# One PSUM bank instead of three for the gate projection, and the LayerNorm sums of eight heads moved into the scan loop, in a fused attention and FFN layer

## The chip, the cores and the metric

The kernel runs as one program on all 8 NeuronCores of a Trainium2 chip (two dies of four cores). The batch of 4 sequences of 2048 tokens is cut by sequence and by half, so that each core has 1024 tokens and computes the whole layer for them, with all the weights. The metric is device time in microseconds of the slowest core. A profile is one execution, recorded on its slowest core.

## The reference

What matters of it here, with D = 2048, 16 heads of 128, and `_ln` for the LayerNorm without weights:

```python
def attn(x, Wq, Wv, Wg, Wo, beta, ln_g, ln_b):
    q = (x @ Wq).reshape(B, S, H, Dh)
    v = (x @ Wv).reshape(B, S, H, Dh)
    lam = sigmoid(beta)                       # one per head
    states[t] = lam * states[t - 1] + v[t]    # scan over the tokens
    y = (q * states).reshape(B, S, D)
    y = _ln(y) * ln_g + ln_b                  # over all 2048 columns
    y = y * silu(x @ Wg)
    return y @ Wo

x = _ln(x + attn(x, ...))
x = _ln(x + ffn(x))       # silu(x @ Wgate) * (x @ Wup), then @ Wdown, inner width 8192
```

## The kernel before, in words

The order of the work is written out by hand in Python loops. Each small function under `@blk.tensor`, `@blk.vector`, `@blk.scalar`, `@blk.gpsimd` or `@blk.sync` becomes a block on the queue of TensorE, VectorE (DVE), ScalarE (ACT), GpSimd (POOL) or the DMA queue of SyncE. An engine works through its blocks in the order in which the program emits them, and each block waits on counters of the other engines (`sT`, `sV`, `sS`, `sP`). `wtb(t, bank)` lets TensorE wait until the last reader of a PSUM bank is through: `bank_r[bank]` holds engine and count of that reader. `p[0]` to `p[6]` are the seven float32 PSUM banks of 128 x 512.

The activations stay transposed on the chip: `tbuf` holds x (features on partitions, 1024 tokens), `qbuf` holds q and later y, `bbuf` the gates, `vbuf` the values (tokens on partitions). A weight panel is 256 columns wide and 1 MB in float32; GpSimd asks for it by DMA, which also casts it to bf16.

1. Q projection (L329), 32 groups of 16 matmuls 128x512.
2. The state carried in from the first half of the sequence (L361 to L405), then the V projection (L451) and its carry (L429, L493).
3. The scan stage, in which the change lies. Two loops run over `hg` (2 head groups of 8 heads) and `ci` (8 chunks of 128 tokens): 16 slots. In each slot TensorE first does 8 small scan matmuls 128x128 (L590) into banks 2 and 3 or 4 and 5; DVE turns them into states (L620, with the last state of the chunk before) and multiplies them into `qbuf` (L636). Then `emit_g_group()` is called twice. It is one gate group: 16 matmuls 128x512 of x @ Wg (L549) into a bank of `gbanks = [0, 1, 6]`, used in turn, and on ACT one Silu (L564) of this bank into `bbuf`. With 8 panels, 2 tiles and 2 halves of the tokens there are 32 groups, two for each slot. So a group waits for the Silu of the third group before it.
4. The sums for the LayerNorm over y, which has features on partitions: for each of the 16 heads DVE squares `qbuf` into one of the two halves of `sqscr` (L656, 128x1024), and TensorE adds up y and its square over the partitions by four matmuls with a column of ones (L668, L672; result 1x512 each): y into bank 0 and 1, squares into bank 2 and 3, one bank for each half of the tokens. DVE may write a half of `sqscr` when the sums of the head two before are done.
5. The statistics on single rows (L692 to L714), their broadcast by TensorE (L722, L723), and on DVE four passes for each of 32 tiles (L746 to L755): normalise, scale, multiply by the gate.
6. Output projection (L927) with eviction on DVE (L941), residual and second LayerNorm (L784 to L846), transposes (L873).
7. FFN: gate and up (L1111, L1142), Silu (L1129), product (L1162), down (L1205) with accumulation on DVE (L1221), and the third LayerNorm.

The lines that say which bank a gate group takes and who frees it:

```python
gbanks = [0, 1, 6]
...
        bk = gbanks[ggrp % 3]
...
            wtb(t, bk)
...
        bank_r[bk] = ("S", cnt["S"])
```

Of the kernel before, what the change touches and what calls it, by code (L numbers as in the profile page):

```python
# [9 lines left out]
AF = mybir.ActivationFunctionType  # L10
ALU = mybir.AluOpType
# [27 lines left out]
def build_program(c: Cfg):  # L39
# [78 lines left out]
    def tick(inst, e, k=1):  # L118
        inst.then_inc(semmap[e], k)
        cnt[e] += k  # L120
        return cnt[e]
# [388 lines left out]
    if c.stop == "V":  # L510
        return dbg_finish()

    Ggroups = [(pi, dtl, n2) for pi in range(NPAN) for dtl in range(NDT)
               for n2 in range(NN2)]
    mil_pool_scan = {}
    gbanks = [0, 1, 6]
    ggrp_idx = [0]

    @blk.gpsimd
# [6 lines left out]
    def emit_g_group():  # L526
        ggrp = ggrp_idx[0]
        if ggrp >= len(Ggroups):
            return
        ggrp_idx[0] += 1  # L530
        pi, dtl, n2 = Ggroups[ggrp]
        dt = pi * NDT + dtl
        slot = pi % 2
        bk = gbanks[ggrp % 3]
        first_of_panel = (dtl == 0 and n2 == 0)
        if first_of_panel and pi >= 2:
            @blk.gpsimd
            def _(g, pi=pi, slot=slot):
                g.wait_ge(sT, mil[("gpdone", pi - 2)])
                mil[("wgp", pi)] = panel_dma(g, "g", pi, slot)  # L540

        @blk.tensor
        def _(t, pi=pi, slot=slot, dtl=dtl, n2=n2, bk=bk, ggrp=ggrp,
              first_of_panel=first_of_panel):
            if first_of_panel:
                dwait(t, mil[("wgp", pi)])
            wtb(t, bk)
            for k in range(KT):
                inst = t.matmul(  # L549
                    p[bk][:, 0:NT],  # L550
                    warena[:, slot * WSL + k * PW + dtl * 128:
                           slot * WSL + k * PW + (dtl + 1) * 128],
                    tbuf[:, k * TOK + n2 * NT: k * TOK + (n2 + 1) * NT],
                    start=(k == 0), stop=(k == KT - 1))
            mil[("gmm", ggrp)] = tick(inst, "T")
            bank_w[bk] = ("T", cnt["T"])
            if dtl == NDT - 1 and n2 == NN2 - 1:
                mil[("gpdone", pi)] = cnt["T"]

        @blk.scalar  # L560
        def _(sc, dt=dt, n2=n2, bk=bk, ggrp=ggrp):
            sc.wait_ge(sT, mil[("gmm", ggrp)])

            inst = sc.activation(  # L564
                bbuf[:, dt * TOK + n2 * NT: dt * TOK + (n2 + 1) * NT],
                p[bk][:, 0:NT], AF.Silu)
            mil[("gsil", ggrp)] = tick(inst, "S")
        bank_r[bk] = ("S", cnt["S"])

    for hg in range(NHG):  # L570
        for ci in range(NCH):
            par = ci % 2
            bks = (2, 3) if par == 0 else (4, 5)

            @blk.tensor
            def _(t, hg=hg, ci=ci, bks=bks):
                if hg == 0 and ci == 0:
                    t.wait_ge(sV, mil["v_done"])
                    t.wait_ge(sV, mil["carry0_done"])
                if hg == 0 and ci < 2:  # L580
                    for b in bks:
                        wtb(t, b)
                if ci >= 2:
                    t.wait_ge(sV, mil[("sdve", hg, ci - 2)])
                elif hg > 0:
                    t.wait_ge(sV, mil[("sdve", hg - 1, NCH - 2 + ci)])
                for hl in range(HG):
                    h = hg * HG + hl
                    bk = bks[hl // 4]
                    inst = t.matmul(  # L590
                        p[bk][:, (hl % 4) * 128:(hl % 4 + 1) * 128],
                        vbuf[:, ci * D + h * 128: ci * D + (h + 1) * 128],
                        decay[:, h * 128:(h + 1) * 128],
                        start=True, stop=True)
                mil[("smm", hg, ci)] = tick(inst, "T")
                for b in bks:
                    bank_w[b] = ("T", cnt["T"])

            @blk.vector
            def _(v, hg=hg, ci=ci, par=par, bks=bks):  # L600
                v.wait_ge(sT, mil[("smm", hg, ci)])
                if ci > 0:
                    v.wait_ge(sV, mil[("sdve", hg, ci - 1)])
                elif hg > 0:
                    v.wait_ge(sV, mil[("sdve", hg - 1, NCH - 1)])
                if (hg, ci - 2) in mil_pool_scan:
                    v.wait_ge(sV, mil_pool_scan[(hg, ci - 2)])
                elif hg > 0 and ci < 2:
                    v.wait_ge(sV, mil_pool_scan[(hg - 1, NCH - 2 + ci)])
                for hl in range(HG):  # L610
                    h = hg * HG + hl
                    bk = bks[hl // 4]
                    st_sl = states[:, (par * HG + hl) * 128:
                                   (par * HG + hl + 1) * 128]
                    if ci == 0:
                        car = carry0[:, h:h + 1]
                    else:
                        car = states[:, ((1 - par) * HG + hl) * 128 + 127:
                                     ((1 - par) * HG + hl) * 128 + 128]
                    inst = v.scalar_tensor_tensor(  # L620
                        st_sl, wpow[:, h * 128:(h + 1) * 128], car,
                        p[bk][:, (hl % 4) * 128:(hl % 4 + 1) * 128],
                        ALU.mult, ALU.add)
                tick(inst, "V")
                mil[("sdve", hg, ci)] = cnt["V"]
                for b in bks:
                    bank_r[b] = ("V", cnt["V"])
                v.wait_ge(sV, cnt["V"])
                if hg == 0 and ci == 0:
                    v.wait_ge(sV, mil["q_done"])  # L630
                for hl in range(HG):
                    h = hg * HG + hl
                    st_sl = states[:, (par * HG + hl) * 128:
                                   (par * HG + hl + 1) * 128]
                    ysl = qbuf[:, h * TOK + ci * 128: h * TOK + (ci + 1) * 128]
                    inst = v.tensor_mul(ysl, ysl, st_sl)  # L636
                mil_pool_scan[(hg, ci)] = tick(inst, "V")

            emit_g_group()
            emit_g_group()  # L640
    while ggrp_idx[0] < len(Ggroups):
        emit_g_group()
    mil["y_done"] = mil_pool_scan[(NHG - 1, NCH - 1)]
# [1 line left out]
    if c.stop == "SCAN":  # L645
        return dbg_finish()

    for h in range(H):
        @blk.vector
        def _(v, h=h):  # L650
            if h == 0:
                v.wait_ge(sV, mil["y_done"])
            if h >= 2:
                v.wait_ge(sT, mil[("l1mm", h - 2)])
            ysl = qbuf[:, h * TOK:(h + 1) * TOK]
            inst = v.scalar_tensor_tensor(  # L656
                sqscr[:, (h % 2) * TOK:(h % 2) * TOK + TOK],
                ysl, 1.0, ysl, ALU.mult, ALU.mult)
            mil[("l1sq", h)] = tick(inst, "V")

        @blk.tensor
        def _(t, h=h):
            t.wait_ge(sV, mil[("l1sq", h)])
            if h == 0:
                for b in range(4):
                    wtb(t, b)
            for n2 in range(NN2):
                t.matmul(p[n2][0:1, 0:NT], onesb_c[:, 0:1],  # L668
                         qbuf[:, h * TOK + n2 * NT: h * TOK + (n2 + 1) * NT],
                         start=(h == 0), stop=(h == H - 1),  # L670
                         skip_group_check=True)
                inst = t.matmul(  # L672
                    p[2 + n2][0:1, 0:NT], onesb_c[:, 0:1],
                    sqscr[:, (h % 2) * TOK + n2 * NT:
                          (h % 2) * TOK + (n2 + 1) * NT],
                    start=(h == 0), stop=(h == H - 1), skip_group_check=True)
            mil[("l1mm", h)] = tick(inst, "T")
    mil["l1mm_done"] = cnt["T"]
    for b in range(4):
        bank_w[b] = ("T", mil["l1mm_done"])  # L680

    for n2 in range(NN2):
        mu = sscr[0:1, n2 * NT:(n2 + 1) * NT]
# [5 lines left out]
        def _(v, n2=n2, mu=mu, var=var, rs=rs):  # L689
            v.wait_ge(sT, mil["l1mm_done"])  # L690
            v.wait_ge(sV, cnt["V"])
            tick(v.tensor_scalar_mul(mu, p[n2][0:1, 0:NT], 1.0 / D), "V")  # L692
            v.wait_ge(sV, cnt["V"])
            tick(v.tensor_scalar_mul(var, p[2 + n2][0:1, 0:NT], 1.0 / D), "V")
            v.wait_ge(sV, cnt["V"])
            tick(v.tensor_mul(rs, mu, mu), "V")
            v.wait_ge(sV, cnt["V"])
            mil[("l1var", n2)] = tick(v.tensor_sub(var, var, rs), "V")
        bank_r[n2] = ("V", cnt["V"])
        bank_r[2 + n2] = ("V", cnt["V"])  # L700

        @blk.scalar
        def _(sc, n2=n2, var=var, rs=rs):
# [638 lines left out]
```

## Time and profile before

| what | us |
|---|---|
| median of 2 runs | 2259.03 |
| the two runs | 2256.6 and 2261.46 |
| the profiled execution, its own time | 2262.36 |
| its span on core 5, the slowest, from first to last instruction | 2260.7 |
| spans of the eight cores | 2245.8 to 2260.7 |

The profile gives busy time for each engine: PE is TensorE's matmuls, PEld its weight loads, which run beside them; DVE, ACT and POOL are VectorE, ScalarE and GpSimd. A row of the timeline merges instructions of one line: its first number is the start, its second the stretch from the first start to the last end. Square brackets at its end give the idle time of the engine before it, and who ended it. PEclk is the clock granted to TensorE as a share of full speed: 1.00 is 2.4 GHz, 0.50 is 1.2 GHz. A matmul of 512 columns has a length of some 0.38 us, but the next one starts 0.216 us after it: they overlap.

### The profile page before, as it was taken

To read this page: it belongs to the slowest core of one execution; us is meant where nothing else is said; L and a number is where in the kernel's file an instruction comes from. 1 tells how busy PE (TensorE), PEld (TensorE's weight loads), DVE (VectorE), ACT (ScalarE), POOL (GpSimd) and SP (SyncE) were. 2 spreads that over 40 slices of the span, in tenths; PEclk is the share of its full clock that TensorE was granted. 3 is DMA by queue.
4 is the path that set the end of the run, shared out by engine and by line. 5 is a ranking of instruction groups with operands and counts; after the bars stand their busy time and mean duration, and the time that the engine had idled before them with its cause. 6 is when DMAs were issued, how large, how long until landed. Compare 5 with 4: busy or idle time off the path is not lost.

```text
span 2260.7 us, 24978 instructions; the slowest of 8 cores (2245.8 to 2260.7 us)
## 1 busy us (share of the span) xinstructions
PE 1914.0 (85%) x9770; PEld 959.7 (42%) x9770; DVE 561.0 (25%) x1223; ACT 343.1 (15%) x402; POOL 109.8 (5%) x229
## 2 busy tenths in 40 slices
PE   2898999921776469999999999999999999997752
PEld 1347864300554334444444444444444444443321
DVE  1222234578324530000111111111110111111146
ACT  1000015300001102222111112112112112110001
POOL 1000000000000000000000000000000000000000
PEclk9999999955878769999999999999999999999876
DMA  9652344430042034446444434435435435423232
GB/s 135 107 93 38 58 68 68 70 74 0 1 77 91 21 54 77 75 75 112 73 77 75 78 72 86 80 59 93 75 56 93 75 56 96 79 42 64 38 75 112
DMA packets 33459, 161.01 MB, mean 71 GB/s; under 512 B 3652, under 2 KB 3652, under 8 KB 23108
## 3 DMA queue, kind: packets, MB, share of 16 engines
q0 software_dynamic: 30752, 142.62, 36.8%
q1 hardware_dynamic: 2020, 12.60, 1.7%
q10 hardware_dynamic: 576, 4.19, 0.4%
q8 instruction: 84, 1.38, 0.2%
q14 instruction: 27, 0.22, 0.0%
HBM read 293.62 MB, written 8.39 MB: 134 GB/s over the span
## 4 chain that ended last, share of the span: by engine, by line
PE 79%; DVE 10%; DMA 6%; issue 3%; ACT 1%; DVEq 0%; POOL 0%; ACTq 0%; POOLq 0%
PE p L1111 20%; PE p L1142 20%; PE p L1205 18%; PE p L451 5%; PE p L927 5%; PE p L549 5%; PE p L329 4%; DMA warena<-wd_t 2%; DMA warena<-wq 1%; DMA tbuf<-x_t 1%; DMA warena<-wo 1%; DVE sqscr L746 1%; DVE sqscr L748 1%; DVE qbuf L755 1%; DVE sqscr L980 1%
## 5 line engine op out<-in xcount | busy, mean ns | idle before, releaser
L1111 PE MATMUL p<-tbuf,warena 128*128 128x512 bf16 x2048 | 465.6, 381 | 8.2 <-DMA warena<-wgu_t 8.2
L1142 PE MATMUL p<-tbuf,warena 128*128 128x512 bf16 x2048 | 462.9, 379 | 0.0
L1129 ACT ACT_TABLE_LOAD x128 | 164.2, 1283 | 1016.7 <-PE p L1111 1016.7
L1111 PEld LDWEIGHTS p<-tbuf,warena 128*128 128x128 bf16 x2048 | 200.9, 98 | 252.1 <-issue 12.5
L1142 PEld LDWEIGHTS p<-tbuf,warena 128*128 128x128 bf16 x2048 | 200.4, 98 | 241.7
L1205 PE MATMUL p<-warena,vbuf 128*128 128x512 bf16 x1024 | 239.6, 398 | 62.3 <-DMA warena<-wd_t 38.4
L927 PE MATMUL p<-warena,qbuf 128*128 128x256 bf16 x1024 | 155.6, 304 | 134.6 <-DVE bbuf L941 78.0
L1205 PE MATMUL p<-warena,qbuf 128*128 128x512 bf16 x1024 | 222.3, 379 | 0.0
L1205 PEld LDWEIGHTS p<-warena,vbuf 128*128 128x128 bf16 x1024 | 103.0, 101 | 198.2 <-issue 88.8
L927 PEld LDWEIGHTS p<-warena,qbuf 128*128 128x128 bf16 x1024 | 109.4, 107 | 182.2 <-issue 148.8
L1221 DVE TENSOR_TENSOR bbuf<-bbuf,p 128x512 bf16<-128x512 bf16 x128 | 88.0, 687 | 382.4 <-PE p L1205 382.4
L1205 PEld LDWEIGHTS p<-warena,qbuf 128*128 128x128 bf16 x1024 | 100.2, 98 | 120.8
L329 PE MATMUL p<-tbuf,warena 128*128 128x512 bf16 x512 | 114.3, 387 | 42.4 <-DMA warena<-wq 38.7
L1162 DVE TENSOR_TENSOR qbuf<-sscr,p 128x512 bf16<-128x512 f32 x64 | 44.1, 688 | 408.5 <-PE p L1142 408.5
L1162 DVE TENSOR_TENSOR vbuf<-sscr,p 128x512 bf16<-128x512 f32 x64 | 44.0, 688 | 398.9 <-PE p L1142 398.9
L1071 POOL DMA_DIRECT2D warena<-wgu_t x128 | 67.7, 534 | 971.9 <-PE p L1142 799.8
L549 PE MATMUL p<-tbuf,warena 128*128 128x512 bf16 x512 | 114.8, 383 | 0.0
L451 PE MATMUL p<-warena,tbuf 128*128 128x256 bf16 x1024 | 113.7, 273 | 0.0
L451 PEld LDWEIGHTS p<-warena,tbuf 128*128 128x128 bf16 x1024 | 99.8, 98 | 13.6 <-issue 2.0
L329 PEld LDWEIGHTS p<-tbuf,warena 128*128 128x128 bf16 x512 | 50.6, 99 | 105.7 <-issue 48.0
L564 ACT ACT_TABLE_LOAD x32 | 41.1, 1283 | 316.3 <-PE p L549 316.3
L1129 ACT ACTIVATE sscr<-p 128x512 f32<-128x512 f32 x128 | 76.4, 597 | 1.4
(119 smaller groups left out, 683.0 us busy)
## 6 DMA issues: line engine op xcount, KB each, us to landing
warena<-wgu_t POOLq DMA_DIRECT2D x128, 512.0 KB, 8.1
warena<-wd_t POOLq DMA_DIRECT2D x32, 1024.0 KB, 14.7
warena<-wq POOLq DMA_DIRECT2D x8, 1024.0 KB, 9.9
warena<-wv POOLq DMA_DIRECT2D x8, 1024.0 KB, 10.4
warena<-wg POOLq DMA_DIRECT2D x8, 1024.0 KB, 10.4
warena<-wo POOLq DMA_DIRECT2D x8, 1024.0 KB, 18.7
sscr<-x_loc SPq DMA_DIRECT2D x8, 1024.0 KB, 5.9
tbuf<-x_t POOLq DMA_DIRECT2D x1, 4096.0 KB, 30.7
```

The costliest lines, as they stand in the source:

```text
L329: inst = t.matmul(p[bk][:, 0:NT], warena[:, slot * WSL + k * PW + dtl * 128: slot * WSL + k * PW + (dtl + 1) * 128], tbuf[:, k * TOK + n2 ...
L451: inst = t.matmul(p[bk][:, 0:PW], tbuf[:, k * TOK + ci * 128: k * TOK + (ci + 1) * 128], warena[:, slot * WSL + k * PW: slot * WSL + (k + ...
L549: inst = t.matmul(p[bk][:, 0:NT], warena[:, slot * WSL + k * PW + dtl * 128: slot * WSL + k * PW + (dtl + 1) * 128], tbuf[:, k * TOK + n2 ...
L564: inst = sc.activation(bbuf[:, dt * TOK + n2 * NT: dt * TOK + (n2 + 1) * NT], p[bk][:, 0:NT], AF.Silu)
L927: inst = t.matmul(p[bk][:, 0:PW], qbuf[:, k * TOK + ci * 128: k * TOK + (ci + 1) * 128], warena[:, pl * WSL + k * PW: pl * WSL + (k + 1) * ...
L1071: return dtick(g.dma_start(AP(warena, slot * GUSL, [[WARENA, 128], [1, GUSL]]), AP(wgu_t.tensor, pj * 128 * GUSL, [[GUSL, 128], [1, GUSL]] ...
L1111: inst = t.matmul(p[gbk][:, 0:NT], warena[:, (j % 2) * GUSL + k * OPW + ot * 128: (j % 2) * GUSL + k * OPW + (ot + 1) * 128], tbuf[:, k * ...
L1129: inst = sc.activation(sscr[:, SIL_OFF + (gg % 2) * NT: SIL_OFF + (gg % 2 + 1) * NT], p[gbk][:, 0:NT], AF.Silu)
L1142: inst = t.matmul(p[ubk][:, 0:NT], warena[:, (2 + j % 2) * GUSL + k * OPW + ot * 128: (2 + j % 2) * GUSL + k * OPW + (ot + 1) * 128], tbuf ...
L1162: inst = v.tensor_mul(buf[:, off + ot * TOK + n2 * NT: off + ot * TOK + (n2 + 1) * NT], sscr[:, SIL_OFF + (gg % 2) * NT: SIL_OFF + (gg % 2 ...
L1205: inst = t.matmul(p[bk][:, 0:512], buf[:, off + ot * TOK + ci * 128: off + ot * TOK + (ci + 1) * 128], warena[:, WD_OFF + sub * WDSL + klo ...
L1221: inst = v.tensor_add(asl, asl, p[bk][:, 0:512])
```

## The change

Three things are edited.

- `gbanks` becomes `[0]`: all gate groups write bank 0, and each waits for the Silu of the group just before it.
- The squares of the sums move from DVE (`scalar_tensor_tensor`) to ACT (`activation` with Square), and the sums use two banks in place of four: y goes to `p[1]`, squares to `p[6]`, with the two halves of the tokens on partition 0 and partition 32 of the same bank.
- Squares and sums are in a function `emit_l1sums(h)`. For heads 0 to 7 it is called in the second head group of the scan stage, once a slot, after the two gate groups; for heads 8 to 15 after the stage, as before.

The statistics rows then read `p[1]` and `p[6]` at partition 0 or 32. The broadcast matmuls still write banks 0 to 3.

```diff
+    def emit_l1sums(h):
+        @blk.scalar
+        def _(sc, h=h):
+            if h < HG and NHG > 1:
+                sc.wait_ge(sV, mil_pool_scan[(0, NCH - 1)])
+            elif h == HG * (NHG - 1) or (NHG == 1 and h == 0):
+                sc.wait_ge(sV, mil["y_done"])
+            if h >= 2:
+                sc.wait_ge(sT, mil[("l1mm", h - 2)])
+            inst = sc.activation(sqscr[:, (h % 2) * TOK:(h % 2) * TOK + TOK],
+                                 qbuf[:, h * TOK:(h + 1) * TOK], AF.Square)
+            mil[("l1sq", h)] = tick(inst, "S")
+
+        @blk.tensor
+        def _(t, h=h):
+            t.wait_ge(sS, mil[("l1sq", h)])
+            if h == 0:
+                wtb(t, 1)
+                wtb(t, 6)
+            for n2 in range(NN2):
+                t.matmul(p[1][n2 * 32:n2 * 32 + 1, 0:NT], onesb_c[:, 0:1],
+                         qbuf[:, h * TOK + n2 * NT: h * TOK + (n2 + 1) * NT],
+                         start=(h == 0), stop=(h == H - 1),
+                         skip_group_check=True)
+                inst = t.matmul(
+                    p[6][n2 * 32:n2 * 32 + 1, 0:NT], onesb_c[:, 0:1],
+                    sqscr[:, (h % 2) * TOK + n2 * NT:
+                          (h % 2) * TOK + (n2 + 1) * NT],
+                    start=(h == 0), stop=(h == H - 1), skip_group_check=True)
+            mil[("l1mm", h)] = tick(inst, "T")
+
...
-    gbanks = [0, 1, 6]
+    gbanks = [0]
...
-        bk = gbanks[ggrp % 3]
+        bk = gbanks[0]
...
             emit_g_group()
             emit_g_group()
+            if NHG > 1 and hg == NHG - 1 and ci < min(HG, NCH):
+                emit_l1sums(ci)
...
-            inst = v.scalar_tensor_tensor(
-                sqscr[:, (h % 2) * TOK:(h % 2) * TOK + TOK],
-                ysl, 1.0, ysl, ALU.mult, ALU.mult)
...
+    for h in range(min(HG, NCH) if NHG > 1 else 0, H):
+        emit_l1sums(h)
```

What moves on TensorE, in the second slot of the second head group, from its first gate group to the scan matmuls of the next slot. The names are the tiles written and read: `p2` is a bank of the scan, `sT`, `sV`, `sS` are the counters of TensorE, DVE and ACT. Before:

```order
L549 MATMUL p0<-tbuf,warena 128x512 [waits sS]
L549 MATMUL p0<-tbuf,warena 128x512 x15
L542 UNCONDITIONAL_BRANCH
L549 MATMUL p1<-tbuf,warena 128x512 [waits sS]
L549 MATMUL p1<-tbuf,warena 128x512 x15
L575 UNCONDITIONAL_BRANCH
L590 MATMUL p2<-decay,vbuf 128x128 [waits sV]
```

And the same slot after the change:

```order
L580 MATMUL p0<-tbuf,warena 128x512 [waits sS]
L580 MATMUL p0<-tbuf,warena 128x512 x15
L573 UNCONDITIONAL_BRANCH
L580 MATMUL p0<-tbuf,warena 128x512 [waits sS]
L580 MATMUL p0<-tbuf,warena 128x512 x15
L526 UNCONDITIONAL_BRANCH
L533 MATMUL p1<-qbuf,onesb_c 1x512 [waits sS]
L537 MATMUL p6<-sqscr,onesb_c 1x512
L533 MATMUL p1<-qbuf,onesb_c 1x512
L537 MATMUL p6<-sqscr,onesb_c 1x512
L606 UNCONDITIONAL_BRANCH
L621 MATMUL p2<-decay,vbuf 128x128 [waits sV]
```

Both gate groups now write p0, and four sum matmuls that wait for ACT stand between this slot and the scan matmuls of the next one. In the first head group the slots look the same without the four sum matmuls.

On ACT, from a gate group of the second head group on (L514, L560 and L591 are jumps from block to block). Before:

```order
L564 ACTIVATE bbuf<-p0 128x512 [waits sT]
L560 UNCONDITIONAL_BRANCH
L564 ACTIVATE bbuf<-p1 128x512 [waits sT]
L560 UNCONDITIONAL_BRANCH
L564 ACTIVATE bbuf<-p6 128x512 [waits sT]
```

And after the change:

```order
L595 ACTIVATE bbuf<-p0 128x512 [waits sT]
L591 UNCONDITIONAL_BRANCH
L595 ACTIVATE bbuf<-p0 128x512 [waits sT]
L514 UNCONDITIONAL_BRANCH
L522 ACTIVATE sqscr<-qbuf 128x1024 [waits sV,sT]
L591 UNCONDITIONAL_BRANCH
L595 ACTIVATE bbuf<-p0 128x512 [waits sT]
```

A Square of 1024 elements stands behind every second Silu, in a block of its own.

## Rows read from the trace of the kernel before

**Rows 1.** The page's head and busy times, share of the span and instructions

```profile
span 2260.7 us, 24978 instructions; the slowest of 8 cores (2245.8 to 2260.7 us)
PE 1914.0 (85%) x9770; PEld 959.7 (42%) x9770; DVE 561.0 (25%) x1223; ACT 343.1 (15%) x402; POOL 109.8 (5%) x229
```

**Rows 2.** Stretches: busy time of each engine, granted clock, DMA share, GB/s

```profile
core 5: us, PE busy (x) PEld busy (x) DVE busy (x) ACT busy (x) POOL busy (x), PEclk, DMA share, GB/s
316.00:437.00 121.00, 119.36 (x640) 57.44 (x638) 55.64 (x258) 59.83 (x64) 4.28 (x9) 0.99 0.34 53
437.00:458.00 21.00, 16.21 (x64) 4.51 (x64) 16.96 (x15) 0.33 (x1) 1.01 (x2) 1.00 0.98 149
458.00:485.00 27.00, 7.87 (x9) 2.42 (x9) 16.44 (x18) 4.01 (x4) 0.00 (x0) 0.54 0.32 69
```

**Rows 3.** Groups by line: count | busy us, mean ns | idle before, releaser

```profile
L549 PE MATMUL p<-tbuf,warena 128*128 128x512 bf16 x512 | 114.8, 383 | 0.0
...
L564 ACT ACT_TABLE_LOAD x32 | 41.1, 1283 | 316.3 <-PE p L549 316.3
...
L564 ACT ACTIVATE bbuf<-p 128x512 bf16<-128x512 f32 x32 | 19.1, 597 | 0.4
L656 DVE SCALAR_TENSOR_TENSOR sqscr<-qbuf 128x1024 bf16<-128x1024 bf16 x16 | 18.9, 1223 | 5.2 <-PE p L672 4.2
```

**Rows 4.** Timeline of TensorE, one slot of the scan stage: start, length, what

```profile
324.89 0.61 PE L590 MATMUL p<-decay,vbuf 128*128 128x128 bf16 x8
325.34 7.07 PE L549 MATMUL p<-tbuf,warena 128*128 128x512 bf16 x32
332.25 0.61 PE L590 MATMUL p<-decay,vbuf 128*128 128x128 bf16 x8
```

**Rows 5.** Timeline, from the last gate groups to the first sum

```profile
428.29 7.07 PE L549 MATMUL p<-tbuf,warena 128*128 128x512 bf16 x32
...
435.44 1.28 ACT L564 ACT_TABLE_LOAD   x1 [1.56 <-PE p L549]
...
436.73 0.60 ACT L564 ACTIVATE bbuf<-p 128x512 bf16<-128x512 f32 x1
...
437.72 0.38 PE L668 MATMUL p<-qbuf,onesb_c 128*1 128x512 bf16 x1 [2.36 <-ACT bbuf L564]
```

**Rows 6.** Timeline, the last head's sums and the first statistics row

```profile
456.37 0.38 PE L668 MATMUL p<-qbuf,onesb_c 128*1 128x512 bf16 x1
...
457.01 0.38 PE L672 MATMUL p<-sqscr,onesb_c 128*1 128x512 bf16 x1
457.57 0.68 DVE L692 TENSOR_SCALAR sscr<-p 1x512 f32<-1x512 f32 x1 [1.35 <-PE p L672]
```

**Rows 7.** ACT at other sizes: groups by line, then the timeline of one Sqrt

```profile
L265 ACT ACTIVATE decay<-sscr 128x128 bf16<-128x128 f32 x16 | 4.7, 294 | 0.0
...
L293 ACT ACTIVATE sscr<-sscr 128x16 f32<-128x16 f32 x8 | 1.0, 200 | 0.0
...
460.68 1.28 ACT L706 ACT_TABLE_LOAD   x1 [23.35 <-DVE sscr L698]
461.98 0.72 ACT L706 ACTIVATE sscr<-sscr,epsc 1x512 f32<-1x512 f32 x1
```

**Rows 8.** Output projection behind its gaps (timeline), V projection warm (chain of waits)

```profile
692.10 8.92 PE L927 MATMUL p<-warena,qbuf 128*128 128x256 bf16 x64 [4.52 <-DVE bbuf L941]
...
720.24 10.01 PE L927 MATMUL p<-warena,qbuf 128*128 128x256 bf16 x64 [5.05 <-DVE bbuf L941]
...
750.47 8.92 PE L927 MATMUL p<-warena,qbuf 128*128 128x256 bf16 x64 [5.45 <-DVE bbuf L941]
...
202.25 14.08 PE p L451 x128
```

**Rows 9.** Short stretches of TensorE: length, PE busy, granted clock, DMA share, GB/s

```profile
436.00:438.00 2.00, 0.28 (x2) 1.00 0.32 41
...
691.50:692.00 0.50, 0.00 (x0) 1.00 0.05 16
692.00:692.50 0.50, 0.40 (x3) 0.50 0.00 0
```

More of the change, by code:

```diff
@@ L646, in build_program @@
         return dbg_finish()
[L648 to L655, printed above, removed]
-            inst = v.scalar_tensor_tensor(
-                sqscr[:, (h % 2) * TOK:(h % 2) * TOK + TOK],
-                ysl, 1.0, ysl, ALU.mult, ALU.mult)
[L659 to L677, printed above, removed]
+    for h in range(min(HG, NCH) if NHG > 1 else 0, H):
+        emit_l1sums(h)
     mil["l1mm_done"] = cnt["T"]
-    for b in range(4):
-        bank_w[b] = ("T", mil["l1mm_done"])
+    bank_w[1] = ("T", mil["l1mm_done"])
+    bank_w[6] = ("T", mil["l1mm_done"])
     for n2 in range(NN2):
@@ L691, in _ @@
             v.wait_ge(sV, cnt["V"])
-            tick(v.tensor_scalar_mul(mu, p[n2][0:1, 0:NT], 1.0 / D), "V")
+            tick(v.tensor_scalar_mul(mu, p[1][n2 * 32:n2 * 32 + 1, 0:NT],
+                                     1.0 / D), "V")
             v.wait_ge(sV, cnt["V"])
-            tick(v.tensor_scalar_mul(var, p[2 + n2][0:1, 0:NT], 1.0 / D), "V")
+            tick(v.tensor_scalar_mul(var, p[6][n2 * 32:n2 * 32 + 1, 0:NT],
+                                     1.0 / D), "V")
             v.wait_ge(sV, cnt["V"])
@@ L698, in _ @@
             mil[("l1var", n2)] = tick(v.tensor_sub(var, var, rs), "V")
-        bank_r[n2] = ("V", cnt["V"])
-        bank_r[2 + n2] = ("V", cnt["V"])
+        bank_r[1] = ("V", cnt["V"])
+        bank_r[6] = ("V", cnt["V"])
         @blk.scalar
```

## Prediction

> **What bounds the kernel now.** Three views answer that, in this order. The page says that TensorE is busy for 85% of the span, DVE for 25% and ACT for 15% [rows 1]: TensorE is the engine whose idle time has to be explained, and the others matter where it waits for them. The stretches cut the part that the change touches out of the span [rows 2]. From 316 to 437 us, the scan stage, TensorE is busy for 119.4 of 121 us while DVE works 55.6 and ACT 59.8: TensorE is the limit, with nothing to spare, and the two others have half of the stage free. From 437 to 458 us, the LayerNorm sums, TensorE is busy 16.2 and DVE 17.0 of 21 us: there DVE squares a head in 1.22 us [rows 3] and TensorE follows it. From 458 to 485 us is the chain on single rows of statistics, at granted clock 0.54.
>
> The groups of instructions then give the work of the scan stage [rows 3]: 512 gate matmuls of 114.8 us in all, with idle 0.0 before them, and on ACT 32 Silus of 0.60 us with 32 table loads of 1.28 us. ACT pays a load for each Silu although the function never changes, and nobody notices, since three banks let TensorE run on. One slot is read off the timeline [rows 4]: scan matmuls start at 324.89, the two gate groups at 325.34, the next scan matmuls at 332.25. So a slot is 7.36 us: 0.45 for the scan and 2 x 3.455 for two groups.
>
> **Part 1: one gate bank instead of three.** Every gate group now waits until the Silu of the group just before it has read p0. Queued behind that wait is everything on TensorE: the other group, the scan matmuls, the sums. The price of this wait stands in the trace once, at the end of the stage, where the first sum waits for the last Silu [rows 5]. The matmuls end at 435.36 (428.29 + 7.07), the table load starts at 435.44, Silu at 436.73 and takes 0.60, TensorE starts again at 437.72: 2.36 us idle. The last matmul also drains for 0.38 us where the next would have come after 0.216, so the loss against an unbroken stream is 2.36 + 0.16 = 2.52 us, and a group takes 3.455 + 2.52 = 5.98 us. Between the second group of a slot and the next slot the scan matmuls (0.45) fit into the wait. In head group 0 a slot thus takes 2 x 5.98 = 11.96 instead of 7.36: 4.60 more, times 8 = **+36.8 us**.
>
> **Part 2: sums inside the second half.** In each slot of head group 1 ACT has to do Silu, Silu, Square, and TensorE's sums wait for the Square. This Square shows nowhere in the trace. I price it from ACT rows of other sizes [rows 3, 7]: 16 elements 200 ns, 128 elements 294, 512 elements 597, which is 0.79 to 0.84 ns an element, so 597 + 512 x 0.79 = 1.00 us for 1024. Lower bound 0.81 (slope alone, no fixed part), upper bound 1.44 (twice the 0.72 us of the 512-element square root). I take 1.00, since three rows lie on one line. The load before it is 1.28, as before each of the 32 Silus. TensorE's idle time before the sums is then 0.08 + 1.28 + 0.01 + 0.60 (Silu), 0.05 (to the next load, my choice; 0.01 from a load to its Silu), 1.28 + 1.00 (Square), 0.39 (signal, [rows 5]) = 4.7 us. The slot: 5.98 (first group and wait) + 3.62 (second group with drain) + 4.7 + 0.86 (four sum matmuls of 0.216, [rows 6]) + 0.45 (scan) = 15.61 instead of 7.36: 8.25 more, times 8 = **+66.0 us**. Half of that is Part 1's wait again, the rest is Square and sums standing in line on TensorE, whose own queue was full already.
>
> **Part 3: what the tail gives back.** Before, from the nominal end of the gate matmuls (428.29 + 32 x 0.216 = 435.20) to the first statistics row on DVE (457.57, [rows 6]) went 22.4 us. Now the sums of 8 heads are done, and 8 Squares of 0.05 + 1.28 + 1.00 = 2.33 us follow each other on ACT, slower per head than DVE's 1.22. Counted from the end of the sums of head 7: the Square of head 7 ended 1.25 earlier (0.39 + 0.86), 8 x 2.33 = 18.6, then 0.39 for the signal and 1.20 from the first matmul of the last head to DVE (456.37 to 457.57): 19.0 us. So **-3.4 us**. DVE loses 16 x 1.22 = 19.6 us of work, which brings nothing beyond that: in the scan stage it was not the limit, and behind it the chain starts from the sums.
>
> **Part 4: edits that I cost at nothing.** Sums now go to partitions 0 and 32 of p1 and p6. If the two halves overlapped on TensorE, a slot would save 0.43 (3.4 in all); if each switch cost a drain of 0.16, 32 switches would cost 5. Reading row 32 instead of row 0 on DVE: same sizes, zero either way to within a row's 0.68 us. The gate weights of the later panels have more time to arrive, and the output weights are still asked for after the last gate group; everything behind that group moves with them.
>
> **Part 5: the clock.** The 2.36 us gap left the granted clock at 1.00, the 2.4 GHz level [rows 9], so I leave head group 0 at full clock. The gap before the sums is 4.7 us, and the nearest rows for it are in the output projection [rows 8]: five gaps of 4.52, 5.28, 5.05, 5.81 and 5.45 us, of which the first, the third and the last are shown. At the end of the shortest the clock is still 1.00 and is 0.50 (1.2 GHz) when TensorE resumes [rows 9]. The 64 matmuls behind the five gaps take 8.92, 8.88, 10.01, 8.96 and 8.92 us, where 128 of the same width take 14.08 warm in the V projection, so 7.04 for 64: 2.1 us lost per gap on average. With 4.7 us just above the shortest of them, I count three of four: 8 x 0.75 x 2.1 = **+12.6 us**; bounds 0 and 8 x 3.0 = 24.
>
> The Trainium skill, in "TensorE: Matmul & The Clock Gate", section "A second HAM failure mode: psum-queue depth-cycling", speaks against this edit more strongly: cycling through PSUM banks makes small pauses between matmul groups, often enough that the clock swings between its levels. By that rule the short waits too would cost clock, and the sum would be B's below, 2398 to 2426; the single 2.36 us gap here does not show it.
>
> **Sum.** 36.8 + 66.0 - 3.4 + 12.6 = 112.0 us on the profiled execution's own 2262.4 us (span 2260.7): 2374.4. That execution lies 3.3 us above the median of the runs, 2259.0, so I predict 2371 us.
>
> **Rivals.**
> A. The clock holds through the long gaps: 2371 - 12.6 = 2358. For it: the sums before kept 1.00 with TensorE at 16.2 of 21 us [rows 2]. Against it: five of five gaps of that length.
> B. The clock is lost in the short waits as well: 16 in head group 0 and 8 in head group 1, and the rest of the long ones, 26 more. If every second costs 2.1: +27, so 2398; if all do, 2426. For it: after the change TensorE works 3.6 of 5.98 us, far thinner than any part of this stage before. Against it: [rows 9], one case.
> C. Square needs no load because its table is there: 16 loads of 1.28 fewer on the path, -20.5, and gaps of 3.4 us that lose the clock less often: 2345. Against it: 32 of 32 Silus load again [rows 3].
> D. A load that changes the function costs more than one that repeats it. Priced with one more load time of 1.28 for each Square in a slot and each first Silu behind one, 16 x 1.28 = 20.5: 2392. Against it: the Sqrt after the Silus has its load at 460.68 and starts at 461.98 [rows 7], no more than for Silu after Silu.
> The Trainium skill, "ScalarE: Activation LUTs", section "What ACT_TABLE_LOAD costs", gives a drain of about 1380 ns beside the 1283 ns load for each switch to another set; by it 16 switches would add 22 us. The load time agrees with the trace (1283 ns), the drain does not show in it.
> E. Not slower: DVE was the limit. If the scan stage and the sums ran at DVE's pace, taking 19.6 us of squares off it would give 2259.0 - 19.6 = 2239, with every new wait hidden. This decides only if DVE's work in the stage exceeds TensorE's; it is 55.6 against 119.4 us [rows 2], and TensorE's waits are added where TensorE has no slack.
>
> **How the numbers follow.** The forecast (2360 to 2385) has 0.62, A 0.10, B 0.17, C 0.05, D 0.04, E 0.02. Below: A's 2358 with the cheap ends of Square (-3) and overlap (-3) gives 2353. Above: D, and B up to half way, with the dear end of Square (+7): 2410. Outside remain C, E and the upper half of B, under 2 in 10. Two per cent, about what a measurement of this kernel can tell from no change, are 45 us; every case but E lies beyond it on the slow side. E's 2239 is 20 us below, within two per cent; a little of its 0.02 goes to faster. So faster 0.005, same 0.015, slower 0.98.
>
> **What would show it.** Right: in the scan stage TensorE waits some 24 times 2.4 us for ACT's Silu and 8 times 4.7 us for Square, the start of a slot is every 12.0 us in head group 0 and every 15.6 to 18 in head group 1; Squares of 1.0 us each with a load of 1.28; the stage and the sums together last some 254 us instead of 142 (316 to 458, [rows 2]). Wrong if: the granted clock in head group 0 falls below 0.9 (B), no load stands before Square (C), the Square's load is followed by idle time on ACT (D), or the stages behind the sums change their length, which I take as unchanged.

## The result and the profile after

The change makes the kernel slower: ratio of the new time to the old 1.0507, 95% interval 1.0493 to 1.0521, which on the 2259.0 us of before is 2373.6 us. The profiled execution took 2370.4 us, its slowest core 2368.7 us. (Executions in which the cores of one die ran at a lower clock than the other die's are left out of this ratio and of those below.) The prediction was 2371 us, in a range of 2353 to 2410.

The page after, beside [rows 1]: 108 us more of span, but only 15 us more of busy TensorE, 19 us less of DVE and 37 us more of ACT.

```profile
span 2368.7 us, 24853 instructions; the slowest of 8 cores (2358.5 to 2368.7 us)
PE 1928.7 (81%) x9623; PEld 962.3 (41%) x9770; DVE 542.2 (23%) x1207; ACT 380.5 (16%) x434; POOL 109.8 (5%) x229
```

Who TensorE waited for, total, times, longest. The second and third row did not exist before; the others are within 4 us of what they were (the largest difference is the start's wait for the query weights, 34.7 us for 38.7, which no edit touches):

```profile
PE p L934 <- DVE bbuf L948: 80.4, 8, 45.8
PE p L580 <- ACT bbuf L595: 47.4, 24, 2.1
PE p L533 <- ACT sqscr L522: 46.9, 16, 4.7
PE p L934 <- DVE qbuf L762: 43.6, 16, 3.3
```

L580 is the gate group behind a Silu (24 waits of at most 2.1 us: in head group 1 only every second group waits, the other one is covered by the wait for the Square). L533 is the sums behind a Square: 8 in the slots of head group 1 (4.5 to 4.7 us each) and 8 in the tail.

The stretches of the scan stage's two halves and of the tail, beside [rows 2]. TensorE works 70% and 61% of the time where it worked 99%, and the clock granted falls from 0.99 to 0.90 and 0.84:

```profile
315.00:414.00 99.00, 69.51 (x306) 29.91 (x311) 26.63 (x128) 28.20 (x30) 1.59 (x3) 0.90 0.18 32
414.00:545.00 131.00, 79.62 (x344) 33.30 (x349) 26.64 (x128) 46.84 (x47) 1.58 (x3) 0.84 0.14 24
545.00:569.00 24.00, 9.17 (x36) 1.09 (x36) 0.00 (x0) 22.54 (x20) 2.12 (x4) 0.54 0.91 140
```

One group of head group 0 on the timeline, the counterpart of [rows 4, 5]. From one gate group to the next it is 5.73 us, with 2.12 us idle:

```profile
322.29 3.61 PE L580 MATMUL p<-tbuf,warena 128*128 128x512 bf16 x16 [2.12 <-ACT bbuf L595]
325.74 0.61 PE L621 MATMUL p<-decay,vbuf 128*128 128x128 bf16 x8
325.98 1.28 ACT L595 ACT_TABLE_LOAD   x1 [3.84 <-PE p L580]
...
327.27 0.60 ACT L595 ACTIVATE bbuf<-p 128x512 bf16<-128x512 f32 x1
328.02 3.61 PE L580 MATMUL p<-tbuf,warena 128*128 128x512 bf16 x15 [1.67 <-ACT bbuf L595]
```

The pause has two lengths: 2.12 us between the two groups of a slot, and 1.67 us where the scan matmuls stand in it. In 5 of the 8 slots of head group 0 the clock falls after the longer one; the group then takes 5.30 instead of 3.61 us. Such a group on the timeline, and the granted clock inside it:

```profile
358.36 5.30 PE L580 MATMUL p<-tbuf,warena 128*128 128x512 bf16 x15 [2.12 <-ACT bbuf L595]
...
359.50:362.50 3.00, 3.00 (x8) 1.06 (x7) 0.00 (x0) 0.00 (x0) 0.00 (x0) 0.50 0.00 0
```

And the end of the first slot of head group 1. Silu, load, Square on ACT, and only then TensorE, whose next gate group takes 4.54 instead of 3.61 us at the lower clock:

```profile
426.10 1.28 ACT L595 ACT_TABLE_LOAD   x1 [3.84 <-PE p L580]
427.39 0.60 ACT L595 ACTIVATE bbuf<-p 128x512 bf16<-128x512 f32 x1
428.00 1.28 ACT L522 ACT_TABLE_LOAD   x1
429.30 1.06 ACT L522 ACTIVATE sqscr<-qbuf 128x1024 bf16<-128x1024 bf16 x1
430.72 0.50 PE L533 MATMUL p<-qbuf,onesb_c 128*1 128x512 bf16 x2 [4.70 <-ACT sqscr L522]
430.99 0.65 PE L537 MATMUL p<-sqscr,onesb_c 128*1 128x512 bf16 x2
431.57 1.03 PE L621 MATMUL p<-decay,vbuf 128*128 128x128 bf16 x8
432.40 4.54 PE L580 MATMUL p<-tbuf,warena 128*128 128x512 bf16 x16
```

A whole account follows from the starts of the 32 table loads of L595 (each marks the end of a gate group): they run from 320.25 over 420.37 (the first of head group 1) to 544.61, and the first statistics row on DVE starts at 569.16. Before they ran from 321.69 over 380.51 to 435.44 and 457.57. The stage's length from its first scan matmul to that row is 254.7 us against 141.7, 113.0 more:

| part | forecast, us | measured, us |
|---|---|---|
| head group 0, waits | +36.8 | +32.9 (16 steps of 5.73 = 91.7, before 58.8) |
| head group 0, clock | 0 | +8.4 (5 of 16 steps take 7.42) |
| head group 1, waits, Square, sums | +60.3 | +54.5 |
| head group 1, clock | +12.6 | +14.8 |
| last Silu's load to first statistics row | +2.4 | +2.4 (24.6, before 22.1) |
| sum | +112.1 | +113.0 |

The forecast's terms are divided here at the table loads, so that its +66.0 and -3.4 appear as +60.3 and +2.4 (the last wait for a Square lies in the tail). A step here is the time from one load of L595 to the next. A step with the Square takes 9.09 us when the clock holds (x5_fill below shows it in six of its seven); in the changed kernel the seven such steps took 11.35 five times, 10.92 and 10.77, which is 14.8 us more.

### The profile page after: what moved, and what is told of

It reads as the page before. It is cut to its first block, busy times and chain, and to the rows that moved or that the text cites. A ratio compares the mean times of both kernels' runs of the same rounds, so it can differ in the third digit from the quotient of the medians.

```text
span 2368.7 us, 24853 instructions; the slowest of 8 cores (2358.5 to 2368.7 us)
## 1 busy us (share of the span) xinstructions
PE 1928.7 (81%) x9623; PEld 962.3 (41%) x9770; DVE 542.2 (23%) x1207; ACT 380.5 (16%) x434; POOL 109.8 (5%) x229
## 4 chain that ended last, share of the span: by engine, by line
PE 76%; DVE 9%; ACT 5%; DMA 5%; issue 4%; DVEq 0%; POOL 0%; ACTq 0%; POOLq 0%
PE p L1118 19%; PE p L1149 19%; PE p L1212 17%; PE p L580 6%; PE p L451 5%; PE p L934 5%; PE p L329 4%; DMA warena<-wd_t 2%; ACT L595 1%; DMA tbuf<-x_t 1%; DMA warena<-wo 1%; DVE sqscr L755 1%; DVE sqscr L753 1%; DVE qbuf L762 1%; ACT L522 1%
## 5 line engine op out<-in xcount | busy, mean ns | idle before, releaser
L1118 PE MATMUL p<-tbuf,warena 128*128 128x512 bf16 x2006 | 461.8, 380 | 10.1 <-DMA warena<-wgu_t 8.0
L1149 PE MATMUL p<-tbuf,warena 128*128 128x512 bf16 x2006 | 460.2, 379 | 2.2
L1136 ACT ACT_TABLE_LOAD x128 | 164.2, 1283 | 1015.4 <-PE p L1118 1015.4
L1118 PEld LDWEIGHTS p<-tbuf,warena 128*128 128x128 bf16 x2048 | 200.8, 98 | 250.7 <-issue 10.3
L1149 PEld LDWEIGHTS p<-tbuf,warena 128*128 128x128 bf16 x2048 | 200.4, 98 | 241.6
L580 PE MATMUL p<-tbuf,warena 128*128 128x512 bf16 x498 | 133.5, 424 | 48.8 <-ACT bbuf L595 47.4
L329 PE MATMUL p<-tbuf,warena 128*128 128x512 bf16 x502 | 115.8, 392 | 39.5 <-DMA warena<-wq 34.7
L595 ACT ACT_TABLE_LOAD x32 | 41.1, 1283 | 408.2 <-PE p L580 408.2
L580 PEld LDWEIGHTS p<-tbuf,warena 128*128 128x128 bf16 x512 | 53.4, 108 | 123.6 <-issue 81.8
L329 PEld LDWEIGHTS p<-tbuf,warena 128*128 128x128 bf16 x512 | 51.1, 100 | 103.7 <-issue 47.1
```

What stands on the lines that cost most here:

```text
L329: inst = t.matmul(p[bk][:, 0:NT], warena[:, slot * WSL + k * PW + dtl * 128: slot * WSL + k * PW + (dtl + 1) * 128], tbuf[:, k * TOK + n2 ...
L580: inst = t.matmul(p[bk][:, 0:NT], warena[:, slot * WSL + k * PW + dtl * 128: slot * WSL + k * PW + (dtl + 1) * 128], tbuf[:, k * TOK + n2 ...
L595: inst = sc.activation(bbuf[:, dt * TOK + n2 * NT: dt * TOK + (n2 + 1) * NT], p[bk][:, 0:NT], AF.Silu)
L1118: inst = t.matmul(p[gbk][:, 0:NT], warena[:, (j % 2) * GUSL + k * OPW + ot * 128: (j % 2) * GUSL + k * OPW + (ot + 1) * 128], tbuf[:, k * ...
L1136: inst = sc.activation(sscr[:, SIL_OFF + (gg % 2) * NT: SIL_OFF + (gg % 2 + 1) * NT], p[gbk][:, 0:NT], AF.Silu)
L1149: inst = t.matmul(p[ubk][:, 0:NT], warena[:, (2 + j % 2) * GUSL + k * OPW + ot * 128: (2 + j % 2) * GUSL + k * OPW + (ot + 1) * 128], tbuf ...
```

## The experiments

Theory W: TensorE, which had no slack in this stage, stands in line behind ACT, 2.1 us for each Silu and 4.5 us for each Square, and loses clock by standing. Rival K: what costs is the work that the change puts on ACT (16 Squares, 16 loads). Rival N, for the clock: the pauses alone cost, the granted clock is of no account. Lengths below are from the stage's first scan matmul to the first statistics row, in the profiled execution of each.

**x1_one_bank.** The kernel before and this:

```diff
-    gbanks = [0, 1, 6]
+    gbanks = [0]
-        bk = gbanks[ggrp % 3]
+        bk = gbanks[0]
```

Expected:

> The kernel before with one edit: all gate groups write bank 0. Sums stay on DVE behind the stage. Theory W (TensorE waits in line for ACT): every group but the first costs 5.73 us as in the first head group of the changed kernel, so a slot is 11.46 instead of 7.35 us, 16 x 4.1 = 66 us, and 10 groups lose the clock for 1.7 us each: +80 us, 2341. Rival K (the loss is ACT's added squares and table loads): nothing of them is here, so under +20 us, below 2280.

Measured: 1.0365 (1.0337 to 1.0392), stage 227.1 us, +85.4 on before. With no Square on ACT at all three quarters of the loss are there: K falls as the main cause. The table of waits of this kernel:

```profile
PE p L927 <- DVE bbuf L941: 79.2, 8, 45.5
PE p L549 <- ACT bbuf L564: 58.9, 31, 2.1
```

Every group but the first waits, 31 times: 16 times 2.12 us inside a slot and 15 times 1.67 us between two slots, where the scan matmuls fill the rest. 12 of the 31 steps take 7.4 us, the others 5.73. All 12 follow one of the 16 pauses of 2.12 us, none a pause of 1.67 us. It is the same on the other cores of this profile: 10 to 12 of 16, and none of 15.

**x2_two_banks.** The changed kernel with a second gate bank:

```diff
-    gbanks = [0]
+    gbanks = [0, 7]
-        bk = gbanks[0]
+        bk = gbanks[ggrp % 2]
+    def gtile(bk):
+        return ptr[:, :].bitcast(F32) if bk == 7 else p[bk][:, 0:NT]
```

Expected:

> The changed kernel, gate groups in turn in bank 0 and in bank 7 (free in this stage). Squares on ACT and the wait of the sums stay. Theory W: head group 0 goes back to 7.35 us a slot (-40 us), head group 1 to 7.4 + 4.4 (wait for the Square) + 0.5 (sums) + about 2 of clock = 14.3 us a slot instead of 16.8 (-20): 2375 - 60 = 2315. Rival K: ACT has the same work as in the changed kernel, so the time stays within 10 us of 2375.

Measured: 1.0243 (1.0219 to 1.0266), that is 2314 us, stage 194.3, 60.4 less than in the changed kernel with ACT's work untouched. Head group 0 is back at steps of 3.45 and 3.90 us throughout: two banks are as good as three. What stays are the waits for the Square:

```profile
386.48 1.06 ACT L522 ACTIVATE sqscr<-qbuf 128x1024 bf16<-128x1024 bf16 x1
387.89 0.59 PE L533 MATMUL p<-qbuf,onesb_c 128*1 128x512 bf16 x2 [4.70 <-ACT sqscr L522]
...
402.18 1.06 ACT L522 ACTIVATE sqscr<-qbuf 128x1024 bf16<-128x1024 bf16 x1
403.38 0.38 PE L533 MATMUL p<-qbuf,onesb_c 128*1 128x512 bf16 x2 [4.49 <-ACT sqscr L522]
```

**x3_dve_squares.** The changed kernel, squares back on DVE where the change calls them:

```diff
-            inst = sc.activation(sqscr[:, (h % 2) * TOK:(h % 2) * TOK + TOK],
-                                 qbuf[:, h * TOK:(h + 1) * TOK], AF.Square)
...
+            inst = v.scalar_tensor_tensor(
+                sqscr[:, (h % 2) * TOK:(h % 2) * TOK + TOK],
+                ysl, 1.0, ysl, ALU.mult, ALU.mult)
```

Expected:

> The changed kernel with the 16 squares on DVE again, in the same places; one gate bank as in the change. Theory W: DVE has the square ready when TensorE ends the second group, so the sums (0.5) and the scan (0.45) fit into the 2.1 us wait for Silu; a slot of head group 1 is 11.46 plus about 1 us of clock instead of 16.8 (-35 us), and 8 squares in the tail take 1.23 instead of 2.37 us each (-9): 2375 - 44 = 2331. If the one bank and not the Square were all of the loss, -9 alone: 2366.

Measured: 1.0297 (1.0265 to 1.0328), 2326 us, stage 209.9, 44.9 less. TensorE waits 31 times for Silu. In the slots it no longer waits for a square; in the tail it does so 7 times, 4.3 us in all.

**x4_sums_later.** The changed kernel, with ACT's order kept and the sum matmuls of a head one slot later:

```diff
             if NHG > 1 and hg == NHG - 1 and ci < min(HG, NCH):
-                emit_l1sums(ci)
+                if ci >= 1:
+                    emit_l1mm(ci - 1)
+                emit_l1sq(ci)
```

Expected:

> The changed kernel; the squares stay on ACT in the same order, only the four sum matmuls of a head go one slot later on TensorE, so that the Square they need is long done. Theory W: the 4.4 us wait becomes the 2.1 us wait for Silu with sums and scan inside it, a slot of head group 1 is 11.46 plus about 1 us of clock instead of 16.8: -35 us, 2340, with no work taken away. Rival K: the same work on ACT, so no change, 2375.

Measured: 1.0367 (1.0347 to 1.0387), 2342 us, stage 228.2, 26.5 less in the stage and about 32 less in time, where 35 were expected. None of the work was taken away; four matmuls a head stand elsewhere. The timeline shows that sums and scan lie inside the wait for Silu, and the Square beside the next gate group:

```profile
441.25 0.38 PE L534 MATMUL p<-qbuf,onesb_c 128*1 128x512 bf16 x2
441.41 1.28 ACT L596 ACT_TABLE_LOAD   x1 [5.53 <-PE p L581]
441.47 0.38 PE L538 MATMUL p<-sqscr,onesb_c 128*1 128x512 bf16 x2
441.79 0.62 PE L622 MATMUL p<-decay,vbuf 128*128 128x128 bf16 x8
...
443.31 1.28 ACT L522 ACT_TABLE_LOAD   x1
443.44 3.61 PE L581 MATMUL p<-tbuf,warena 128*128 128x512 bf16 x16 [1.03 <-ACT bbuf L596]
444.61 1.06 ACT L522 ACTIVATE sqscr<-qbuf 128x1024 bf16<-128x1024 bf16 x1
```

The stage's gain is smaller than expected for two reasons that its steps show. 12 of 31 steps are at 7.4 us, 6 of them in head group 1, where the expected 1 us a slot is some 5. And only seven of the eight waits for a Square lie between two gate groups; the eighth opens the tail, which stays at 24.6 us with all its loads and Squares. This is the sharpest test of K, and K expected no change.

**x5_fill.** The changed kernel with more matmuls, whose result nobody reads: 6 behind each gate group, and 9 more ahead of each wait for a Square in the slots.

```diff
+    def emit_fill(n):
+        @blk.tensor
+        def _(t, n=n):
+            for i in range(n):
+                t.matmul(ptr[:, :].bitcast(F32), ident[:, :],
+                         tbuf[:, 0:NT], start=True, stop=True)
...
+        emit_fill(6)
...
             if NHG > 1 and hg == NHG - 1 and ci < min(HG, NCH):
+                emit_fill(9)
                 emit_l1sums(ci)
```

Expected:

> The changed kernel with more work on TensorE: 6 matmuls 128x512 into the unused bank 7 behind every gate group and 9 more ahead of each wait for a Square (their result is read by nobody). 6 take 1.3 us of the 2.1 us wait for Silu, with the scan 1.75; 15 take 3.2 of the 4.4 us wait for the Square. If the lost clock is 22 us (8 in head group 0, 14 in head group 1), as the trace of the changed kernel says, it stays at 1.00 and 192 + 72 added matmuls make the kernel faster by 20 us: 2355. If the clock costs nothing there, no change or a few us slower: 2375 to 2380.

Measured: 2349.2 us profiled and 2355.5 in another execution; no interval is to be had from two. The profile decides: stage 231.8 us, 22.9 less than in the changed kernel. All steps of head group 0 are 5.73 us, those with the Square 9.31 once and 9.09 six times, where they were mostly 11.35. The stretches of the two halves have the clock at 0.98 and 1.00 (0.90 and 0.84 in the changed kernel):

```profile
317.00:412.00 95.00, 85.14 (x429) 38.86 (x430) 27.66 (x133) 30.08 (x32) 2.12 (x4) 0.98 0.19 34
412.00:525.00 113.00, 97.47 (x494) 42.76 (x493) 25.58 (x125) 45.11 (x45) 1.12 (x3) 1.00 0.16 29
```

So the clock's share of the loss is 23 us, and N falls: 264 useless matmuls made the kernel faster.

**x8_one_load.** The changed kernel, with the eight Squares of the tail in one program block:

```diff
-    for h in range(min(HG, NCH) if NHG > 1 else 0, H):
-        emit_l1sums(h)
...
+    emit_sq(range(8, H))
+    for h in range(8, H):
+        want = mil[("l1mm", h)]
+        emit_l1sums(h, sq=False)
```

Expected:

> The changed kernel with the Squares of heads 8 to 15 in one program block on ACT. If the table load belongs to the block, one load of 1.28 us stands before eight Squares instead of eight: 7 x 1.3 = 9 us less, 2366. If it belongs to the function or to each activation, no change: 2375.

Measured: 1.0481 (1.0381 to 1.0581), stage 246.2, 8.5 less. One load stands before all eight Squares, of which the rows show the first four; the whole run has 9 loads for its 16 Squares:

```profile
549.15 1.28 ACT L545 ACT_TABLE_LOAD   x1
550.45 2.00 ACT L545 ACTIVATE sqscr<-qbuf 128x1024 bf16<-128x1024 bf16 x2
552.77 2.00 ACT L545 ACTIVATE sqscr<-qbuf 128x1024 bf16<-128x1024 bf16 x2 [0.33 <-PE p L528]
```

So in these kernels a load stands before the first activation of a block, also where the function stays the same. The interval of this ratio is wide: three executions took 2365.4 to 2367.0 us, one 2387.8. By the ratio alone this kernel can't be told from the changed one; the verdict rests on these rows.

**x6_bank7, x7_split_tail, x9_act_last.** What the idea of the change is worth without its waits: gate groups in three banks, squares on DVE, and all four sums in the one bank that is free:

```diff
+    def srow(i):
+        return ptr[:, :].bitcast(F32)[i * 32:i * 32 + 1, 0:NT]
...
-                t.matmul(p[1][n2 * 32:n2 * 32 + 1, 0:NT], onesb_c[:, 0:1],
+                t.matmul(srow(n2), onesb_c[:, 0:1],
...
-                    p[6][n2 * 32:n2 * 32 + 1, 0:NT], onesb_c[:, 0:1],
+                    srow(2 + n2), onesb_c[:, 0:1],
```

x7_split_tail squares heads 9, 12 and 15 on ACT in one block, x9_act_last heads 14 and 15 (`ACT_HEADS = [14, 15]`). Expected:

> What the waits leave: three gate banks as before the change, squares on DVE, the sums of heads 0 to 7 in the second head group as in the change, all four sums on partitions 0, 32, 64 and 96 of bank 7. Theory W: no wait is left; TensorE gets 8 x (0.3 to 0.5) = 2.4 to 4 us more in the stage, the tail is 8 squares of 1.23 us that start before the gate matmuls end: the first statistics row comes 11 us earlier than in the kernel before. 2250, ratio 0.995. If moving the sums into the full stage is bad by itself: 2261 or more.

> As x6_bank7, and heads 9, 12 and 15 of the tail are squared on ACT in one block (one load, 1.28 + 3 x 1.06 us) beside five on DVE (6.2 us): 3.5 us less than x6_bank7, 2246.

> As x7_split_tail, but ACT squares heads 14 and 15, the last that TensorE sums, instead of 9, 12 and 15. In x7_split_tail TensorE waited 3.95 us for ACT's head 9, and DVE's next squares waited behind it. Theory W: this wait goes, the first statistics row comes 2.9 us earlier than there (6.4 us behind the last Silu's table load instead of 9.3), 2246. Rival (the tail is bound by DVE and ACT work in sum): six DVE squares are 7.4 us instead of 6.2, no gain.

| kernel | ratio, 95% interval | stage, us | last Silu's load to first statistics row, us |
|---|---|---|---|
| before | 1 | 141.7 | 22.1 |
| x6_bank7 | 0.9954 (0.9933 to 0.9975) | 131.9 | 9.3 |
| x7_split_tail | 0.9959 (0.9922 to 0.9997) | 131.8 | 9.3 |
| x9_act_last | 0.9947 (0.9932 to 0.9961) | 130.5 | 7.9 |

All three are faster than the kernel before by some 0.5%, though x7's interval only just leaves out no change; the three can't be told apart by their ratios. x6 gives 9.8 us of stage where 11 were expected. x7 missed: its tail is as long as x6's. Its timeline names the wait; TensorE takes the heads in order, head 9 comes from ACT, ACT starts on it only behind the last Silu, and DVE stands still because both halves of `sqscr` wait for sums:

```profile
438.54 0.60 ACT L623 ACTIVATE bbuf<-p 128x512 bf16<-128x512 f32 x1
439.15 1.28 ACT L533 ACT_TABLE_LOAD   x1
440.45 2.95 ACT L533 ACTIVATE sscr<-qbuf 128x1024 bf16<-128x1024 bf16 x3
441.65 0.58 PE L562 MATMUL ptr<-qbuf,onesb_c 128*1 128x512 bf16 x1 [3.95 <-ACT sscr L533]
...
442.79 2.36 DVE L547 SCALAR_TENSOR_TENSOR sqscr<-qbuf 128x1024 bf16<-128x1024 bf16 x2 [2.83 <-PE ptr L566]
```

With ACT's heads last (x9) the tail is 1.4 us shorter, half of the 2.9 expected, and the rival (no gain) missed too. The expected 6.4 us left out DVE: its last five squares run from 441.03 to 446.79, until 6.1 us behind the last Silu's load, and then the sums of the last three heads, at the lower clock by then, follow each other without a pause up to the first statistics row at 448.59. DVE bounds most of this tail:

```profile
440.68 1.28 ACT L623 ACT_TABLE_LOAD   x1 [1.56 <-PE p L608]
441.03 5.76 DVE L547 SCALAR_TENSOR_TENSOR sqscr<-qbuf 128x1024 bf16<-128x1024 bf16 x5 [1.40 <-PE ptr L566]
...
448.59 0.68 DVE L725 TENSOR_SCALAR sscr<-ptr 1x512 f32<-1x512 f32 x1 [1.79 <-PE ptr L566]
```

## Why the prediction was right

*The bound.* Right. TensorE had 1.6 us of slack in 121, so what was added to its waits came out as time: 113.0 us of stage, 108.0 us of span (4 of the difference lie in the start's wait for weights).

*Part 1, +36.8.* The mechanism is right and shown by x1 and x2; the size of one wait is 5.73 - 3.45 = 2.28 us instead of 2.52. The step took the signal from ACT to TensorE as 0.39 us from [rows 5], where the sum of head 0 waits. That sum was no sample. In the changed kernel too head 0's sum starts 0.36 us after its Square (429.30 + 1.06 to 430.72), but 23 of the 24 gate groups that wait and the sums of the 15 other heads start 0.14 us after the Silu or Square that they wait for (x2's rows show heads 0 and 1). Over 16 steps that is 3.9 us too much.

*Part 2, +66.0.* Right in mechanism (x3 and x4), 6 us too high in size: 0.24 for each wait for Silu again, and the step with the Square is 9.09 us warm in place of 9.63, since the four sums take 0.53 us in place of 0.86 and start 0.14 us after the Square in place of 0.39. The Square is 1.06 us where 1.00 was taken, with its load of 1.28. "Square and sums standing in line on TensorE" was the part that x4 removed by order alone.

*Part 3.* Right: 24.6 us from the last Silu's load, as forecast, with 2.37 us a head for 2.33.

*Part 4.* The partitions were costed at nothing and gave back 0.3 us a slot, within the bound of 0.43. The stages behind are unchanged: their waits are within 3 us.

*Part 5, +12.6.* The long gaps cost 14.8: each of the seven between two gate groups lost clock, not three of four, at the 2.1 us that was priced. The step that failed is "I leave head group 0 at full clock": the single pause that left the clock at 1.00 was no sample. 5 of 16 short waits lost it, at 1.69 us each, on this core, 4 to 6 of 16 on the other seven. Rival B, priced at +27 more with every second wait, was thus partly true: +8.4. The sign that was named for B, a granted clock below 0.9 in head group 0, was just not met on this core (0.90) and was met on core 6 (0.88 from 315 to 414 us), which lost 6 of 16: it was set where it hardly tells this loss from none. That the total is right to 3 us owes something to this: the waits were 10 us too dear and the clock 11 us too cheap.

The Trainium skill's rule weighed there ("TensorE: Matmul & The Clock Gate", section "A second HAM failure mode: psum-queue depth-cycling") holds in this kernel: one bank makes short pauses, and the clock swings after them, in x1 after 12 of the 16 of 2.12 us.

*Rivals A, C, D, E of the prediction.* A: after none of the seven long gaps between two gate groups did the clock hold for all of what followed; the shortest of these steps is 10.77 us, where 9.09 is warm. C: 16 loads of 1283 ns before 16 Squares. D: on the timeline the Silu behind the first Square has its load at 437.02 and starts at 438.32, no later than a Silu behind a Silu. E: DVE lost 19 us of work and nothing came of it; x3, which gave it back, is faster.

## What to carry to other kernels

Before taking PSUM banks from a stage, read the busy share of TensorE in it: where there is no slack, a bank less turns the whole reading latency of the other engine (load, Silu and signal, 2.3 us here) into time for each group, while the second bank already hides all of it. Work that one engine prepares for another is queued on the consumer one step after its preparation, not behind it: that alone gave back some 30 us here (26.5 in the profiled stage, 32 by the ratios). And a move from a tail into a full stage pays only if it brings no wait: done so, it gained 0.5%.

## What the runs showed that was not expected

- Pauses of 2.12 us between gate groups are enough to lose TensorE's clock from 2.4 to 1.2 GHz: 5 of the 8 in head group 0 of the changed kernel and 12 of the 16 in x1 did. The pauses of 1.67 us beside them, with the eight scan matmuls in between, never did, in any slot or on any core of the two. Nor did the pauses of 0.4 and 0.8 us that 6 added matmuls left (x5). Why one pause of 2.12 us costs clock and the next does not stays open.
- Matmuls with a single output column run side by side if their results lie on different groups of 32 partitions. In x6 the four sums start within 0.01 us, and each slot pays 0.43 us for them (steps of 4.33 instead of 3.90); with two groups, in the changed kernel, they took 0.53. In the kernel before, with all four results on partition 0 of four banks, they start 0.21 to 0.22 us apart (437.72, 437.93, 438.15, 438.36).

```profile
394.32 0.38 PE L537 MATMUL ptr<-qbuf,onesb_c 128*1 128x512 bf16 x1
394.32 0.38 PE L541 MATMUL ptr<-sqscr,onesb_c 128*1 128x512 bf16 x1
394.33 0.38 PE L537 MATMUL ptr<-qbuf,onesb_c 128*1 128x512 bf16 x1
394.33 0.38 PE L541 MATMUL ptr<-sqscr,onesb_c 128*1 128x512 bf16 x1
```

The Trainium skill says so in "TensorE: Matmul & The Clock Gate", section "Why this matters for your kernels", for small-M matmuls: outputs at different multiples of 32 partitions land in different column groups and run concurrently. The trace agrees in the starts.

- Only the sum of head 0 starts 0.36 us after its Square, all others 0.14 us. Its block is the only one in which two more waits, for the banks of the sums (`wtb(t, 1)`, `wtb(t, 6)`), stand behind the wait for the Square. That they are the 0.22 us is not shown; no run was made for it.
